# Adding the norm's gated offset on VectorE, and one output product instead of two parts, in the recurrent layers of a four-layer kernel

### What does this kernel compute?

```python
g = jax.nn.silu(x5[:, :, 4] @ Wg.T)
...
a4 = att.reshape(b, l, H, S)
m = jnp.mean(a4, axis=-1, keepdims=True)
var = jnp.mean((a4 - m) ** 2, axis=-1, keepdims=True)
att = ((a4 - m) * jax.lax.rsqrt(var + EPS)).reshape(b, l, E) * gn_w + gn_b
x = x + att * g @ Wo.T
xn2 = _ln(x, ln2_w, ln2_b)
```

### What does the change do?

VectorE adds `GB` to `YT` once a quarter of `YT` is scaled, in an order that interleaves these adds with the multiplies. TensorE multiplies the sum by Wo in one part, four pairs in a row. A new semaphore, `y_scaled`, orders the add behind its multiply, and `y_ready` now counts the adds.

```diff
-                for part, pair in ((0, 0), (0, 1), (0, 2), (1, 0), (1, 1), (0, 3), (1, 2), (1, 3)):
-                    if part == 0:
-                        pe.wait_ge(gate_offset, 4 * li + 2 * (pair // 2) + 2)
-                        rows(QUARTERS[pair], WRK[:, WO:WO + 512], GB, pair, part=0)
-                        continue
+                for pair in range(4):
                     pe.wait_ge(y_ready, 4 * li + 2 * (pair // 2) + 2)
-                    rows(QUARTERS[pair], WRK[:, WO:WO + 512], YT, pair, part=1).then_inc(wo_ready, 1)
+                    rows(QUARTERS[pair], WRK[:, WO:WO + 512], YT, pair).then_inc(wo_ready, 1)
...
                     nc.vector.tensor_scalar(GB[:, v, :], G2[:, v, :], lnw(li, GNB, c), None,
                                             ALU.mult).then_inc(gate_offset, 1)
+                dve.wait_ge(gate_offset, 4 * (li + 1))
...
+                def add_offset(i):
+                    c, hf = QUARTERS[i] // 2, QUARTERS[i] % 2
+                    v = slice(4 * c + 2 * hf, 4 * c + 2 * hf + 2)
+                    dve.wait_ge(y_scaled, 4 * li + i + 1)
+                    nc.vector.tensor_tensor(YT[:, v, :], YT[:, v, :], GB[:, v, :], ALU.add).then_inc(y_ready, 1)
+
                 for i, q in enumerate(QUARTERS):
...
                     dve.wait_ge(ginv, 4 * li + i + 1)
-                    nc.vector.tensor_tensor(YT[:, v, :], YT[:, v, :], SD[:, v, :], ALU.mult).then_inc(y_ready, 1)
+                    nc.vector.tensor_tensor(YT[:, v, :], YT[:, v, :], SD[:, v, :], ALU.mult).then_inc(y_scaled, 1)
+                    if i:
+                        add_offset(i - 1)
+                add_offset(3)
```

More of the change, by code:

```diff
@@ L216, in build_program @@
                              "scanned", "read_out", "summed"))
-        att_out, centered, squared, gvar, glog, ginv, gate_offset, gscaled, y_ready, wo_ready = (
-            sem(n) for n in ("att_out", "centered", "squared", "gvar", "glog", "ginv", "gate_offset", "gscaled", "y_ready",
+        att_out, centered, squared, gvar, glog, ginv, gate_offset, gscaled, y_scaled, y_ready, wo_ready = (
+            sem(n) for n in ("att_out", "centered", "squared", "gvar", "glog", "ginv", "gate_offset", "gscaled", "y_scaled", "y_ready",
                              "wo_ready"))
```

### What does the profiler show before the change?

One profiled execution on the slowest core, in us unless ns is written; L12 is line 12 of the kernel. 1 busy time (PEld: TensorE's weight loads), 2 busy tenths in 40 slices (PEclk: granted clock), 3 DMA queues, 4 the chain that ended last, 5 costly groups with the idle time before them and its releaser, 6 DMA issues.

```text
span 1268.7 us, 21739 instructions
## 1 busy us (share of the span) xinstructions
PE 1158.3 (91%) x6672; PEld 932.7 (74%) x6672; DVE 955.2 (75%) x2230; ACT 672.6 (53%) x1740; POOL 395.5 (31%) x466
## 2 busy tenths in 40 slices
PE   6986598899989965888999999999999999999988
PEld 3433266699974432367999999998799999999868
DVE  6479936788863499576888878888788887888962
ACT  3430043688863200245666666666666666666772
POOL 2410000466734310011444334434144433443600
PEclk9988899999999987999999999999999999999999
DMA  6550010200012920120111001011001100110001
GB/s 214 69 64 0 0 34 1 108 1 1 1 49 48 112 74 0 34 75 9 34 34 29 25 25 31 23 33 35 9 27 35 33 21 24 33 62 9 5 1 34
DMA packets 36698, 46.14 MB, mean 36 GB/s; under 512 B 7458, under 2 KB 29476, under 8 KB 36004
## 3 DMA queue, kind: packets, MB, share of 16 engines
q1 hardware_dynamic: 36644, 45.46, 15.4%
HBM read 33.92 MB, written 1.05 MB: 28 GB/s over the span
## 4 chain that ended last, share of the span: by engine, by line
PE 52%; DVE 7%; issue 2%; ACT 2%; POOL 1%; SPq 0%; DMA 0%; ACTq 0%
PE bank L769 15%; PE bank L770 14%; PE bank L771 14%; PE bank L836 4%; DVE AR L1368 3%; PE bank L518 2%; PE bank L811 1%; DVE AR L1386 1%; DVE XNT L276 0%; PE bank L631 0%; SPq L428 0%; DVE PB L1631 0%; POOL P L1827 0%; DVE X L1607 0%; ACT HF L1231 0%
## 5 line engine op out<-in xcount | busy, mean ns | idle before, releaser
L1827 POOL TENSOR_TENSOR P<-P,RI 128x257 f32<-128x257 f32 x256 | 151.9, 616 | 316.5 <-DVE RI L1625 316.5
L1175 ACT ACTIVATE P<-bank,NM 128x257 f32<-128x257 f32 x256 | 119.4, 473 | 85.4 <-DVE NM L1614 83.9
L631 PE MATMUL bank<-AR,CONST 128*128 128x512 f32 x144 | 83.6, 737 | 54.0 <-DVE AR L1386 54.0
L631 PEld LDWEIGHTS bank<-AR,CONST 128*128 128x128 f32 x144 | 33.0, 239 | 103.0 <-DVE AR L1386 64.9
L1795 POOL TENSOR_TENSOR P1R<-P1R,RI 128x512 f32<-128x512 f32 x64 | 86.3, 1348 | 51.5 <-DVE RI L1517 51.5
L1614 DVE TENSOR_REDUCE NM<-bank 128x1 f32<-128x257 f32 x256 | 97.2, 417 | 5.5 <-PE bank L771 3.3
L507 PE MATMUL bank<-AR,WRK 128*128 128x512 f32 x208 | 97.1, 623 | 3.0 <-ACT AR L1002 2.8
L1619 DVE TENSOR_TENSOR PT3l<-bank,PT3h 128x512 fp32r<-128x512 f32 x128 | 86.1, 672 | 11.2 <-ACT PT3h L1165 11.2
L1165 ACT CAST PT3h<-bank 128x512 fp32r<-128x512 f32 x128 | 76.1, 594 | 33.4 <-PE bank L836 33.3
L1607 DVE TENSOR_TENSOR X<-bank,X 128x512 f32<-128x512 f32 x128 | 86.8, 678 | 1.5 <-PE bank L811 1.5
L1181 ACT CAST C3h<-bank 128x256 fp32r<-128x256 f32 x128 | 48.1, 375 | 74.8 <-PE bank L771 69.0
(11 more groups left out here) (211 smaller groups left out, 3715.2 us busy)
## 6 DMA issues: line engine op xcount, KB each, us to landing
AR<-AR SPq DMA_DIRECT2D x80, 128.0 KB, 6.0
WQK<-in_w SPq DMA_DIRECT2D x32, 256.0 KB, 2.6
KV<-in_w SPq DMA_DIRECT2D x2, 2048.0 KB, 7.8
WV<-in_wv SPq DMA_DIRECT2D x16, 256.0 KB, 2.6
WO<-in_w SPq DMA_DIRECT2D x32, 128.0 KB, 2.0
WRK<-in_wrk SPq DMA_DIRECT2D x1, 3200.0 KB, 12.1
WRK<-in_wrk SPq DMA_DIRECT2D x1, 2304.0 KB, 12.6
X<-in_x SPq DMA_DIRECT2D x2, 512.0 KB, 4.1
```

Of the source, the lines that this page charges most:

```text
L631: last = nc.tensor.matmul(banks[q][:, :], IDENT, src[:, 2 * q:2 * q + 2, :], start=(n == 0), stop=(n == 8), skip_group_check=True)
L1175: nc.scalar.activation(P3[:, s % 2, tt, 0:T + 1], banks[tt][:, 0:T + 1], ACT.Exp, bias=NM3[:, s % 2, tt:tt + 1], accum_out=RS3[:, s % 2, t ...
L1827: nc.gpsimd.tensor_tensor(P3[:, s % 2, tt, 0:T + 1], P3[:, s % 2, tt, 0:T + 1], RI3[:, s % 2, tt:tt + 1].to_broadcast([P, T + 1]), ALU.mul ...
```

### How long did it take before?

| | |
|---|---|
| measured, median of 3 | 1272.45 us |
| profiled execution's own time | 1270.5 us |
| its span | 1268.7 us |
| TensorE matmul busy | 1158.3 us (91%) |
| VectorE busy | 955.2 us (75%) |
| ScalarE busy | 672.6 us (53%) |
| GpSimd busy | 395.5 us (31%) |

### What happened to the run time?

New time over old: 1.003, so close to no change.

The changed kernel takes 1276.42 us (median of 22 runs, 1272.95 to 1277.90) against 1272.39 us before (22 runs, 1269.57 to 1277.32). The ratio is 1.003, with a 95% interval of 1.0021 to 1.0039: 0.3% slower, some 2.7 to 5.0 us. The prediction was 1277.4 us, range 1273.6 to 1280.6.

What follows compares the result with a forecast made beforehand. VectorE was taken to bound each layer from the second pair's residual add on. Adds 1.0 plus clock 1.6 us gave 2.6 us a layer, 5.2 for two: 1277.6 us; predicted 1277.4 us, range 1273.6 to 1280.6.

Steps and rivals of the forecast that it cites:

- The lower clock: Output product after TensorE's new idle: some 3.3 us at half rate lose 1.6 us a layer, all on the path.
- The adds: Ahead of the output product: interleaved adds make TensorE start near 184.9 us and the second pair's residual add 1.0 us later.
- TensorE ending its last pair earlier helps nothing: Behind the second pair's residual add: VectorE is never ahead, so none of the 7.0 us TensorE work removed sets the end.

### Why was the prediction right, and where two of its terms were not?

**The cause: TensorE idles, and its clock falls.** The old kernel made three of the four pairs of the offset half of the output product while VectorE was still scaling, with the clock at 1.00. Without them, and with the adds ahead of the product, TensorE waits 5.92 us, and the product that follows starts at the lower level, 1.2 GHz: a granted clock of 0.50 over its first 3.7 us in the first layer. Its 32 matmuls take 9.78 us in the first layer and 10.20 us in the second. With three idle-filling pairs of matmuls put back ahead of it, whose results nothing reads, and all else as changed, they take 7.17 us in both at a clock of 1.00, and the kernel takes 1.0003 times the time before (0.9988 to 1.0018) instead of 1.003 (1.0021 to 1.0039). So in these traces the drop takes 2.61 + 3.03 = 5.6 us on the path: the whole of the loss, and a little more.

The Trainium skill, in "TensorE: Matmul & The Clock Gate", Part 1, says of the clock gate that "the default state is throttled, and activity releases the throttle". This case agrees: 0.50 behind the idle, 1.00 behind matmuls of no use.

**The lower clock: right in kind, too small in size.** The prediction took its price, 1.6 us a layer, from transposes behind an idle of 3.77 us. With the adds left out TensorE idled 4.12 us and the product lost 1.69 us in both layers, close to that price. The idle that the change opens is 5.92 us, and there it lost 2.61 and 3.03 us. The two differ in how much of the product the lower level covered. Over the 5.5 us from the product's start the granted clock was 0.69 in both layers behind 4.12 us of idle, where the product began at 1.00, and 0.52 and 0.50 in the changed kernel, where the clock had fallen before the product began.

The length of the idle does not settle this alone. Ahead of the last transposes TensorE idles 3.77 to 3.90 us in each layer of all five traces. Over the 5.5 us from the transposes' start the granted clock was 0.69 or 0.70 in nine of these ten places, and 0.51 in the tenth, the second layer of the kernel with the adds and the idle filled. What makes the difference stays open. Four of these stretches, with the granted clock third from the end: the first layer's product in the changed kernel, the same product behind 4.12 us of idle, and the second layer's last transposes in the kernel with the adds and the idle filled and in the kernel before:

```profile
182.31:187.81 5.50, 5.50 (x13) 4.42 (x14) 3.40 (x8) 0.00 (x0) 0.00 (x0) 0.52 0.00 0
...
181.38:186.88 5.50, 5.50 (x18) 4.56 (x19) 2.86 (x8) 1.69 (x3) 0.00 (x0) 0.69 0.00 0
...
555.92:561.42 5.50, 5.50 (x13) 3.39 (x14) 4.73 (x6) 2.58 (x4) 2.13 (x2) 0.51 0.08 24
...
557.30:562.80 5.50, 5.27 (x14) 2.69 (x15) 5.19 (x6) 2.47 (x4) 2.77 (x2) 0.69 0.07 10
```

**The adds: right.** The first product was to start after the fifth of VectorE's operations, and the second pair's residual add 1.0 us later at full clock. With the idle filled, the adds alone move it from 6.63 to 7.64 us, counted from the start of ScalarE's exponential: 1.01 us.

**"TensorE ending its last pair earlier helps nothing": wrong.** The prediction said that VectorE is never ahead behind the second pair's add. Without the adds and with the idle filled, where TensorE makes one offset pair less than before, that add stands where it stood, 6.63 us, and the last transposes still come 1.24 us earlier in each layer; the kernel takes 1270.33 us, 0.9975 of before (0.9959 to 0.9990). The step missed is TensorE's order: the transposes of the first normalised half stood behind the output product with its fourth offset pair, and ScalarE's evictions, the next square root, GpSimd's subtraction and so VectorE's second normalisation (2.08 us before, 1.36 after) hang on them. That this normalisation is held by GpSimd's subtraction is read from the traces: of its four operations the first took 1.11 us before, and 0.39 in the changed kernel, where it begins 0.11 us before the subtraction ends. In the trace of the kernel before, five of all 64 operations of this line begin while a GpSimd operation has 0.70 us or more to run; each ends 0.15 us behind that operation's end, and the other 59 take 0.42 us at most. No run moved the subtraction by itself. The subtraction and the first operation, before and in the changed kernel:

```profile
194.02 2.04 POOL L1762 TENSOR_TENSOR AR<-AR 128x512 f32<-128x512 f32 x2 [125.56 <-ACT AR L970]
195.10 1.11 DVE L276 TENSOR_SCALAR XNT<-X,MV,VE 128x256 f32<-128x256 f32 x1
...
193.88 2.04 POOL L1768 TENSOR_TENSOR AR<-AR 128x512 f32<-128x512 f32 x2 [126.79 <-ACT AR L966]
195.81 0.39 DVE L276 TENSOR_SCALAR XNT<-X,MV,VE 128x256 f32<-128x256 f32 x1
```

The Trainium skill, in "SBUF — State Buffer", section "Who interferes with whom", says that VectorE in a two-port mode and GpSimd take one pair of ports in turn, and that whoever comes second waits out the other's instruction; the 1.11 us beside 0.39 agrees. That the normalisation runs in such a mode no trace here shows.

**Two errors that met.** At the last transposes of a layer, which open the next stage, the sum is +1.01 (adds) - 1.24 (one part) + 2.61 or 3.03 (clock) = +2.38 or +2.80 us; the trace has 18.80 - 16.42 = 2.38 and 19.22 - 16.42 = 2.80. The prediction had 1.0 + 1.6 = 2.6, right by luck: a clock term too small and a gain left out. With the idle filled, the change would have come out at 1.01 - 1.24 = -0.2 us a layer, no difference that these runs could show.

**What stays open.** The traces give 5.4 us for the two layers, the medians 4.0 (interval 2.7 to 5.0). Each trace is one execution, and identical code differs too: the stretch up to the first layer's exponential was 2.4 us shorter in the changed kernel's trace, and the one between the two layers 1.7 us longer. The traced execution of the kernel before was 1.9 us under its median, that of the changed kernel 0.9 us, so a part of that gap lies in which executions were traced. By the ratios of all runs, 1.003 with the idle and 1.0003 with it filled, the drop costs about 3.4 us for both layers, less than the 5.6 us of the traces, and the two intervals leave room from 0.4 to 6.5 us. The granted clock of all runs points the same way as the traces: its mean was 0.966 over 29 runs of the kernel before, 0.963 over the 22 of the changed one, and 0.965 over the 12 with the adds and the idle filled. It also goes with the spread: of the 29, the five granted 0.970 took 1269.26 to 1272.28 us, and the six granted 0.964 or less 1273.71 to 1277.49.

### What carries over to other kernels?

Before taking "redundant" work off an engine, ask what the engine does instead: here matmuls that nobody reads, put into the wait, kept the clock up and turned a loss of 2.4 to 2.8 us a layer into none. Price a clock drop as a range: here it cost the product behind it 1.69 us after the shorter idle and 2.61 to 3.03 us after the longer, and idles of one length were followed by both a short and a long stretch at the lower level. And where one engine serves two chains in order, look at what stands behind the shortened work in its queue, even if the chain that you follow does not wait for it.

### What did the runs show that was not expected?

Idles of one length did not have one price. TensorE idled 3.90 us ahead of the last transposes in both layers of the kernel with adds and filled idle; over the next 5.5 us the granted clock was 0.69 in the first and 0.51 in the second, and in the second the way from the transposes to the feed-forward took 10.42 us, against 9.93 to 9.99 in the second layer of the other four traces. The adds on VectorE lengthened TensorE's wait from 4.12 to 5.92 us and, through the clock, cost the product another 0.92 and 1.34 us (2.61 and 3.03 against 1.69), about as much again as the 1.01 us by which they delay it.
